# Attention result and residual moved in two column halves, at two other places in the transfer queue

## The edit

`a_xres` is stored and loaded in two column halves of 512, each with semaphores of its own. The store of the first half is queued in the head loop, behind the transfer of row maxima of group 6; the store of the second half keeps the place of the old store. The load of the first half is queued ahead of that store, right after the loads of the next batch row's `a_xin`; the load of the second half comes behind the stacking transfers of n = 2. VectorE waits for each half before the first memory term that goes into it. In the first batch row, whose `a_xres` holds raw weights at first, the first half is loaded where the whole was.

```diff
+            def store(b, part):
+                sp.wait_ge(x1_done, b * NG + (part + 1) * (NG // 2))
+                sp.dma_start(half_of(x1[b], part), xres[:, :, part * (D // 2):(part + 1) * (D // 2)]).then_inc(x1_out[part], 16)
+
+            def load_residual(b, part, has_prev):
+                if has_prev:
+                    sp.wait_ge(x1_out[part], 16 * b)
+                sp.dma_start(xres[:, :, part * (D // 2):(part + 1) * (D // 2)], half_of(x[b], part)).then_inc(xres_in[part], 16)
...
                     load_rows(b + 1)
                 if has_prev:
-                    store(b - 1, b * NG)
+                    load_residual(b, 0, has_prev)
+                    store(b - 1, 1)
                 for n in range(5):
...
-                    if n == 1:
-                        if has_prev:
-                            sp.wait_ge(x1_out, 16 * b)
-                        else:
-                            sp.wait_ge(w_done, 2)
-                        sp.dma_start(xres[:, :, :], x[b].rearrange("(t p) d -> p t d", p=P)).then_inc(xres_in, 16)
+                    if n == 1 and not has_prev:
+                        sp.wait_ge(w_done, 2)
+                        load_residual(b, 0, has_prev)
...
+                    if n == 2:
+                        load_residual(b, 1, has_prev)
                 for g in range(NG):
...
+                    if g == 6:
+                        store(b, 0)
...
-            store(nb - 1, nb * NG)
-            sp.wait_ge(x1_out, 16 * nb)
+            store(nb - 1, 1)
+            for part in range(2):
+                sp.wait_ge(x1_out[part], 16 * nb)
...
-                        if job == ("mem", 0, 0):
-                            dve.wait_ge(xres_in, 16 * (b + 1))
+                        if job in (("mem", 0, 0), ("mem", 2, 0)):
+                            dve.wait_ge(xres_in[job[1] // 2], 16 * (b + 1))
```

More of the change, by code:

```diff
@@ L170, in attention_phase @@
         const_in = sem("a_const_in")
-        xres_in = sem("a_xres_in")
-        x1_out = sem("a_x1_out")
+        xres_in = [sem(f"a_xres_in{i}") for i in range(2)]
+        x1_out = [sem(f"a_x1_out{i}") for i in range(2)]
         ready = sem("a_ready")
@@ L271, in _, with half_of @@
                 turn(0, first_halves(st), st)
-            def store(b, mixes):
-                sp.wait_ge(x1_done, mixes)
-                sp.dma_start(x1[b].rearrange("(t p) d -> p t d", p=P), xres[:, :, :]).then_inc(x1_out, 16)
+            def half_of(rows, part):
+                return rows.rearrange("(t p) d -> p t d", p=P)[:, :, part * (D // 2):(part + 1) * (D // 2)]
+            def store(b, part):
[5 more added lines that the diff above has]
+                sp.dma_start(xres[:, :, part * (D // 2):(part + 1) * (D // 2)], half_of(x[b], part)).then_inc(xres_in[part], 16)
             def batch(b, has_prev, has_next):
```

## The computation

```python
def attn(x, Wq, Wk, Wv, memory, memory_norm, memory_weight):     # x is layernorm(x)
    q, k, v = x @ Wq.T, x @ Wk.T, x @ Wv.T
    qh = q.reshape(b, s, 4, 8, 32); kh, vh = (t.reshape(b, s, 8, 32) for t in (k, v))
    probs = softmax(einsum('bsqhd,bthd->bqhst', qh, kh) * 32 ** -0.5)
    a_dot = einsum('bqhst,bthd->bsqhd', probs, vh)
    sigma_q = elu(q.reshape(b, s, 4, 256))
    a_mem = sigma_q @ memory / (sigma_q @ memory_norm)
    w = sigmoid(memory_weight)
    return a_dot * (1 - w) + a_mem * w
x = x + attn(layernorm(x), ...)
```

## The kernel as it stood

| | before |
|---|---|
| median of 3 runs | 6685.72 us (6682.32 to 6686.45) |
| profiled execution, its own time | 6689.75 us |
| its span | 6687.9 us |
| TensorE matmul busy | 6495.5 us (97%) |
| VectorE busy | 5307.9 us (79%) |
| GpSimd busy | 3564.0 us (53%) |
| ScalarE busy | 2847.7 us (43%) |
| load of `a_xres`, 2048 KB, issue to landing, median | 9.4 us |
| store of `a_xres`, 2048 KB, issue to landing, median | 6.8 us |
| one stacking transfer into `a_qs`, 64 KB, issue to landing, median | 2.0 us |

### Profiler output for the unedited kernel

How to read it: one execution, slowest core, us unless ns; L and a number is a source line. 1 busy time by engine, 2 the same in 40 slices (tenths; PEclk the granted TensorE clock), 3 DMA queues, 4 the chain that set the end, 5 groups by cost and what they waited for, 6 DMA issues and landing times. The chain is left out here.

```text
span 6687.9 us, 99343 instructions
## 1 busy us (share of the span) xinstructions
PE 6495.5 (97%) x34052; PEld 2959.5 (44%) x34052; DVE 5307.9 (79%) x6956; ACT 2847.7 (43%) x3697; POOL 3564.0 (53%) x1883
## 2 busy tenths in 40 slices
PE   7999999999999999999799999999999999999899
PEld 3434444434444434444344444444444444444344
DVE  6667766667766667666699999999999999998787
ACT  3344433444433444334544444444444444444111
POOL 2455444455444555444566676667667666766000
PEclk9999999999999999999899999999999999999999
DMA  4221122221122221122122222222222222222677
GB/s 119 75 66 44 47 70 75 73 67 36 51 74 75 71 66 39 50 75 62 62 78 75 86 79 72 84 81 79 75 86 79 74 82 83 80 72 78 149 185 175
DMA packets 416793, 526.31 MB, mean 79 GB/s; under 512 B 232240, under 2 KB 333104, under 8 KB 416368
## 3 DMA queue, kind: packets, MB, share of 16 engines
q1 hardware_dynamic: 416368, 520.36, 27.3%
HBM read 305.30 MB, written 147.29 MB: 68 GB/s over the span
## 5 line engine op out<-in xcount | busy, mean ns | idle before, releaser
L377 POOL TENSOR_TENSOR a_base<-a_base,a_probs 128x1024 f32<-128x1024 f32 x512 | 1220.6, 2418 | 664.2 <-PE a_ps L511 601.0
L1035 POOL TENSOR_TENSOR c_z<-c_z 128x1024 f32<-128x1024 f32 (+1 forms) x512 | 1096.5, 2142 | 847.7 <-DVE c_z L1310 827.4
L703 DVE TENSOR_REDUCE a_max<-a_ps 128x1 f32<-128x512 f32 x2048 | 1329.3, 685 | 176.9 <-PE a_ps L417 173.6
L1098 PE MATMUL c_y<-c_u_hi,c_toe 128*128 128x512 f16 x3584 | 1359.9, 379 | 7.2 <-DVE c_z L1310 4.7
L1099 PE MATMUL c_y<-c_u_lo,c_toe 128*128 128x512 f16 x3584 | 1359.6, 379 | 0.0
L1100 PE MATMUL c_y<-c_u_hi,c_toe 128*128 128x512 f16 x3584 | 1359.6, 379 | 0.0
L622 ACT ACTIVATE a_probs<-a_score 128x1024 f32<-128x1024 f32 x768 | 772.7, 1024 | 458.4 <-PE a_score L499 427.6
L1310 DVE TENSOR_TENSOR c_z<-c_y,c_cT 128x512 f32<-128x512 f32 x1024 | 678.9, 681 | 180.1 <-PE c_y L1100 175.4
L1189 ACT ACTIVATE c_u_hi<-c_u 128x1024 f16<-128x1024 f32 x512 | 539.9, 1054 | 600.8 <-DVE c_u L1284 591.4
L417 PE MATMUL a_ps<-a_ks,a_qs 96*128 96x512 f16 x2048 | 747.8, 383 | 30.8 <-issue 28.6
L1302 DVE TENSOR_TENSOR c_u_lo<-c_u,c_u_hi 128x1024 f16<-128x1024 f32 x512 | 759.7, 1493 | 3.0 <-ACT c_u_hi L1189 3.0
(11 more groups left out here) (152 smaller groups left out, 9793.5 us busy)
## 6 DMA issues: line engine op xcount, KB each, us to landing
c_toe<-toeplitz_halves SPq DMA_DIRECT2D x64, 704.0 KB, 5.8
a_xin<-in_x SPq DMA_DIRECT2D x64, 512.0 KB, 5.4
a_xres<-in_x SPq DMA_DIRECT2D x16, 2048.0 KB, 9.4
a_qs<-a_qk_hi SPq DMA_DIRECT2D x512, 64.0 KB, 2.0
x_rows<-a_xres SPq DMA_DIRECT2D x16, 2048.0 KB, 6.8
c_xr<-x_rows SPq DMA_DIRECT2D x64, 512.0 KB, 7.1
c_cT<-in_ctx_T SPq DMA_DIRECT2D x64, 512.0 KB, 3.7
c_cr<-in_ctx SPq DMA_DIRECT2D x64, 512.0 KB, 5.2
```

Of the source, the lines that this page charges most:

```text
L377: nc.gpsimd.tensor_tensor(base[:, g % 2, heads, :], base[:, g % 2, heads, :], block_of(g, t)[:, heads, :], ALU.add).then_inc(added, 1)
L703: nc.vector.reduce_max(maxima[:, g % 2, chunk, c:c + 1], bank[:, :], AX_X).then_inc(freed, 1)
L1035: nc.gpsimd.tensor_tensor(zz[:, :, 0:width], zz[:, :, 0:width], zz[:, :, width:2 * width], ALU.add).then_inc(tree_step, 1)
L1098: nc.tensor.matmul(out[:, :], w_hi, hi[:, cols], start=first, stop=False, skip_group_check=True)
```

## Timing with the edit

Faster: a run takes 0.53% less time than it did.

With the change the kernel takes 6651.07 us in the median of six runs (6648.87 to 6653.63). The runs of the kernel before beside them give 6686.09 us (6682.32 to 6693.51), and the ratio is 0.9947 with a 95% interval of 0.9934 to 0.996: faster by 35 us.

A forecast was written before the change was run, and what follows sets the result against it. The prediction took TensorE to bound this stretch, its waits ended by the queue that the 2 MB load slows. 22 us from waits and about 3.4 us from the last store, together about 26 us, gave 6660 us, between 6648 and 6678.

The forecast's parts named there:

- one reading: Before each batch row's first score product: the queue, slowed by the 2 MB load, ends TensorE's wait; 14 waits, 28.6 us.
- takes the load out of the window: Residual load beside the first query stacks: first half issued some 20 us earlier, second behind the next stacks.
- 22 us from the waits: TensorE before the first score products: 1.5 us of each wait's mean 2.0 us goes, in 15 batch rows.
- the shorter last store: End of the stage: the last store is half as long, about 3.4 of 6.8 us less before the next stage.
- The danger that was named: Head loop: new store delays row maxima and transposes, costing TensorE 3.4 us in 15 rows, 51 us; 6711 us; slower 0.05.

## Review

### Why the prediction was right

The forecast was 6660 us, faster, between 6648 and 6678 us; 6651.07 us were measured. It rested on one reading: in each batch row TensorE stood idle before the first score product, because the 2 MB load of the residual, issued directly ahead of the twelve 64 KB transfers ("stacks") that bring the first pair of query tiles to where this product reads them, made these transfers issue and land late.

**The cause is that reading, and the runs show it.** In the batch row that was read the load landed 9.3 us after its issue, just when the last of the twelve stacks was issued, and the others had piled up behind it: they took 2.8 to 7.6 us to land, and 2.0 us each after the change. In all 14 rows with such a wait the product started 0.09 us after the last stack had landed. TensorE's waits before the first score products went from 28.6 to 0.6 us (of the whole idle time there, 28.1 us went). With the whole store left where it was and the load left out, 0.7 us of waits and 6652.65 us were measured. With a half load put among the query stacks the waits were 26.3 us and the time 6688.04 us, as before the change.

The first of the twelve, issued 1.13 us behind the load, took 7.6 us to land where it takes 2.0 us without one. By the Trainium skill, "DMA: Bandwidth & Descriptors", section "Queues, rings and completion order", each DMA engine takes the descriptors of a queue in the order in which they were put there; the trace agrees.

**What the prediction gave to the new place of the load, the halved store mostly does by itself.** It said that the change takes the load out of the window, and took the halving of the store as a gain at the end of the stage alone. But with the store halved and the whole load put back at its old place, the kernel took 6657.01 us, and 4.4 us of waits were left. The 1 MB store and the twelve stacks of the key tiles behind it are issued in 9.9 us rather than 11.3 us, the load starts that much sooner, and these 1.4 us were nearly all that lacked. In this setting, moving the load out is worth the last 6 us or so (the ratios to the kernel before are 0.9955 and 0.9947, with intervals that overlap): 3.8 us of waits (4.4 less 0.6), and in the profiled executions 1.7 us of a row in which the clock fell for a stretch (202.62 us less its wait, 200.92 us after the change). Taking the load out goes as far by itself: without it, and with the whole store, it was the 6652.65 us above. So either part of the change would have been nearly enough. What a whole store gives with the whole load moved behind the next stacks, no run shows.

**The size, term by term.** Forecast were 22 us from the waits, 3.4 us from the shorter last store, 26 us in all; the profiled executions differ by 37.7 us. Two terms that the forecast did not have, a lost overlap and the clock, make 7.3 us of that.

- The waits: expected was that 1.5 of a mean of 2.0 us would go in each of 15 batch rows. There were 14 waits, and nearly all of them went, 28.1 us. The time of the last stack after the change was right (7.0 us behind the first, 2.0 us to land); the estimate kept a reserve that was not needed, though only 0.33 us were to spare. What had made the stack late was seen only in part: the forecast counted the slow issues, and 2.0 us for each landing. In the mean of the 14 rows the time from the first to the twelfth issue fell from 7.73 to 7.12 us, but the landing of the last stack from 3.67 to 2.00 us, which is the larger part.
- Not in the sum: a wait costs more than its idle time. After the change the product starts 0.21 us behind the start of the matmul before it, whose record lasts 0.38 us. A wait takes away that overlap of 0.17 us too, 2.2 us for 13 waits (14 before, one after).
- The last store: from its issue to the first matmul of the next stage it took 3302.99 - 3283.42 = 19.57 us before, and 3267.15 - 3248.84 = 18.31 us after. It gave 1.3 us, not 3.4 us. Half the bytes do not take half the time: 4.4 us to land for 1 MB, 6.8 us for 2 MB. Of these 2.4 us another 1.1 us were lost before that matmul, which was not followed up.
- Not in the sum at all: TensorE's clock. After three of the longest waits of the kernel before, the granted clock fell for a short stretch. Its windows (us; busy us and instructions of PE, PEld, DVE, ACT, POOL; then the granted clock):

```profile
889.00:891.00 2.00, 0.57 (x3) 0.32 (x4) 1.61 (x4) 0.00 (x0) 1.18 (x1) 1.00 0.16 43
892.20:894.20 2.00, 2.00 (x6) 0.68 (x5) 0.87 (x3) 0.00 (x0) 0.00 (x0) 0.50 0.44 105
2507.20:2509.20 2.00, 2.00 (x6) 1.38 (x5) 0.40 (x1) 0.00 (x0) 0.10 (x1) 0.50 0.45 108
2712.00:2714.00 2.00, 2.00 (x6) 0.80 (x6) 0.87 (x3) 0.00 (x0) 0.00 (x0) 0.50 0.43 104
2914.00:2916.00 2.00, 1.73 (x8) 1.18 (x9) 0.97 (x2) 0.00 (x0) 1.40 (x1) 1.00 0.37 88
```

At 0.50 of 2.4 GHz, that is 1.2 GHz, TensorE got through six matmul records in 2 us. What it costs is read from the distance of the first score products of neighbouring rows, less the wait that ended each; the last line is from the kernel after the change:

```profile
890.43 0.38 PE L417 MATMUL a_ps<-a_ks,a_qs 96*128 96x512 f16 x1 [2.51 <-issue]
1093.91 0.38 PE L417 MATMUL a_ps<-a_ks,a_qs 96*128 96x512 f16 x1 [2.10 <-issue]
1295.48 0.38 PE L417 MATMUL a_ps<-a_ks,a_qs 96*128 96x512 f16 x1 [1.88 <-issue]
...
2506.28 0.59 PE L417 MATMUL a_ps<-a_ks,a_qs 96*128 96x512 f16 x1 [3.02 <-issue]
2710.10 0.38 PE L417 MATMUL a_ps<-a_ks,a_qs 96*128 96x512 f16 x1 [2.48 <-issue]
2914.27 0.38 PE L417 MATMUL a_ps<-a_ks,a_qs 96*128 96x512 f16 x1 [2.78 <-issue]
...
1481.74 0.38 PE L429 MATMUL a_ps<-a_ks,a_qs 96*128 96x512 f16 x1
```

The row with the slow stretch took 1093.91 - 890.43 - 2.10 = 201.38 us, the next 1295.48 - 1093.91 - 1.88 = 199.69 us: 1.7 us. The other two with a stretch took 201.34 and 201.39 us in the same way. Three such rows are 5.1 us, and after the change the batch rows between 100 and 3200 us have no such stretch; a row there takes 199.53 us (from 1481.74 to 1681.27 us), 0.16 us less than 199.69 us, which is the lost overlap. So 28.1 us of waits with 2.2 us of overlap, 5.1 us of clock and 1.3 us at the end of the stage are 36.7 of the 37.7 us; the other 1.0 us was not followed up. The medians differ by less, 35.0 us: the profiled execution of the kernel before took 3.7 us more than the median of its runs, and how many slow stretches the other executions had is not known.

**The danger that was named did not come.** The store in the head loop was to cost up to 3.4 us in each row if it stood in the way of the next group's row maxima or transposes. The score products of the head loop have 14.9 us of idle time before and after, and ScalarE's waits for the transposes are 35.3 and 34.9 us.

### What to carry to other kernels

A bulk load can harm an engine that never reads it: look at what is queued behind it, and compare the landing of small transfers beside it (here 2.8 to 7.6 us) with the same ones alone (2.0 us). What matters is whether the load is done well before the last small transfer that somebody waits for is issued, so the moment counts more than the size: 1 MB ahead of the stacks left 0.9 us of waits, the same 1 MB among them 26.3 us. Each place in the queue has someone behind it, though: with the load put sooner, among the key stacks, the old waits went, another engine's wait of up to 8.4 us in a row came, and the time was 6665.44 us. The places of the change were free because nothing is queued behind them for a while: in the row read 21 us behind the first half, 11 us behind the second. Store and load in one queue acted together here: halving the store let the load behind it end almost in time.

### What was not expected of the hardware

Waits of TensorE can cost more than their length. In the kernel before, behind three of them (2.51, 3.02 and 2.48 us) the granted clock stood at 0.50 (1.2 GHz) for a while, 1.7 us each, while behind a fourth of 2.78 us it stayed at 1.00. The length of the wait alone does not decide it. With a half load put among the query stacks there were fifteen waits of 1.5 to 2.3 us before the first score products; the clock fell behind one of 2.27 us, and not behind another of 2.27 us. With the load put back whole behind the halved store it fell once (0.50 from 637.6 to 640.8 us) where TensorE had only short waits, the longest of them 0.9 us. What sets it off is left open by these runs.
